# Column numbers of a one-hot compare read from a PSUM bank

**Trace summary.** How to read it: one execution, slowest core, us unless ns; L and a number is a source line. 1 busy time by engine, 2 the same in 40 slices (tenths; PEclk the granted TensorE clock), 3 DMA queues, 4 the chain that set the end, 5 groups by cost and what they waited for, 6 DMA issues and landing times.

```text
span 2922.3 us, 43047 instructions
## 1 busy us (share of the span) xinstructions
PE 2220.6 (76%) x12267; PEld 1950.5 (67%) x12267; DVE 1590.6 (54%) x4632; ACT 963.6 (33%) x2224; POOL 1814.9 (62%) x1667
## 2 busy tenths in 40 slices
PE   5767777878787787876777787877777878777787
PEld 4657666767676676766666676766676767676666
DVE  6546555556554554555554555555455555555545
ACT  4333333333332333333332333332333333333232
POOL 6766755666566565676566565666567566766653
PEclk7777877778786777887777787777777787887778
DMA  4332222233222222223222232222223222322222
GB/s 131 86 89 79 85 73 85 76 87 86 73 80 82 68 82 79 80 84 88 73 78 81 71 86 78 84 78 80 83 78 89 69 85 80 87 82 79 85 75 50
DMA packets 106951, 237.02 MB, mean 81 GB/s; under 512 B 30580, under 2 KB 54176, under 8 KB 106926
## 3 DMA queue, kind: packets, MB, share of 16 engines
q0 software_dynamic: 79056, 215.91, 26.0%
q1 hardware_dynamic: 27870, 20.81, 2.4%
HBM read 230.13 MB, written 6.62 MB: 81 GB/s over the span
## 4 chain that ended last, share of the span: by engine, by line
PE 45%; issue 21%; another core or an unknown queue 14%; DVE 11%; ACT 4%; POOL 3%; DMA 2%; DVEq 1%; ACTq 1%; POOLq 0%; SPq 0%
PE ps_a L832 29%; PE ps_z L801 10%; PE ps_z L803 5%; DVE lo L639 4%; ACT hi L732 3%; POOL rows L451 3%; DVE onehot L635 3%; DMA rows<-in_x,idx 1%; DVE a_lo L609 1%; ACTq L332 1%; PE ps_m L785 1%; DVEq L332 0%; DVE z L589 0%; ACT a_hi L706 0%
## 5 line engine op out<-in xcount | busy, mean ns | idle before, releaser
L451 POOL DMA_INDIRECT rows<-in_x,idx x1646 | 1812.0, 1101 | 1076.7 <-issue 448.9
L832 PE MATMUL ps_a<-onehot,hi 128*128 128x192 f32 (+4 forms) x4410 | 1218.5, 320 | 396.2 <-issue 202.0
L639 DVE SCALAR_TENSOR_TENSOR lo<-rows,meta,hi 128x256 fp32r<-128x256 f32 x1715 | 816.7, 476 | 966.1 <-ACT hi L732 788.6
L832 PE MATMUL ps_a<-onehot,lo 128*128 128x192 f32 (+4 forms) x4410 | 1218.9, 320 | 145.8 <-issue 143.6
L832 PEld LDWEIGHTS ps_a<-onehot,hi 128*128 128x128 f32 x4410 | 922.0, 227 | 580.1 <-issue 262.4
L832 PEld LDWEIGHTS ps_a<-onehot,lo 128*128 128x128 f32 x4410 | 930.5, 230 | 163.4 <-issue 162.7
L801 PE MATMUL ps_z<-w_parts,a_hi 128*128 128x512 f32 x1568 | 763.7, 489 | 85.7 <-issue 71.8
L732 ACT ACTIVATE hi<-rows,meta 128x256 fp32r<-128x256 f32 x1715 | 738.6, 503 | 251.3 <-DMA rows<-in_x,idx 150.4
L706 ACT ACTIVATE a_hi<-ps_a 128x512 fp32r<-128x512 f32 x392 | 212.8, 595 | 1368.4 <-PE ps_a L832 719.1
L635 DVE TENSOR_SCALAR onehot<-col_iota,key 128x256 fp32r<-128x256 f32 (+4 forms) x1715 | 603.3, 352 | 45.9 <-PE ps_a L832 29.8
L803 PE MATMUL ps_z<-w_parts,a_lo 128*128 128x256 f32 x1568 | 499.7, 319 | 53.9 <-issue 52.0
(11 more groups left out here) (55 smaller groups left out, 196.1 us busy)
## 6 DMA issues: line engine op xcount, KB each, us to landing
rows<-in_x,idx POOLq DMA_INDIRECT x1646
xr<-in_x SPq DMA_DIRECT2D x48, 128.0 KB
out<-z_out SPq DMA_DIRECT2D x48, 128.0 KB
w_raw<-in_L_gnn_weight SPq DMA_DIRECT2D x16, 256.0 KB
raw<-in_src SPq DMA_DIRECT2D x48, 17.5 KB
raw<-in_dst SPq DMA_DIRECT2D x48, 17.5 KB
raw<-in_edge_type SPq DMA_DIRECT2D x48, 17.5 KB
raw<-in_edge_weight SPq DMA_DIRECT2D x48, 17.5 KB
```

What stands on the lines that cost most here:

```text
L451: pool.indirect_dma_start(rows[:, rows_slot(b, t), :], None, x, bass.IndirectOffsetOnAxis(ap=idx[:, b[1] % 2, t:t + 1], axis=0), bounds_ch ...
L639: dve.scalar_tensor_tensor(out=lo[:, slot, :], in0=rows[:, rows_slot(b, t), :], scalar=meta[:, b[1] % 2, 3, t:t + 1], in1=hi[:, slot, :].b ...
L832: ins = pe.matmul(ps_a[:, g % OPEN, h, (begin - g * GN) * R:(stop - g * GN) * R], part[:, slot, h * P:(h + 1) * P], onehot[:, slot, (begin ...
```

**Old kernel.**

- median of 3 runs: 2938.13 us (2904.69 to 2948.24)
- profiled execution: 2924.17 us, span 2922.3 us
- PE, matmuls: 2220.6 us, 76%
- PEld, weight loads: 1950.5 us, 67%
- POOL: 1814.9 us, 62%
- DVE: 1590.6 us, 54%
- ACT: 963.6 us, 33%
- granted TensorE clock, mean: 0.774 of full speed

**Task.**

```python
transformed = jnp.einsum('ni,rio->rno', h, weight)
msg = transformed[rel_type, src] * norm
out = jax.ops.segment_sum(msg, dst, num_segments=h.shape[0])
...
x = _layernorm(x + _L0_gnn_ref(x, L0_gnn_weight, edge_weight1, src, dst, edge_type_16), axis=-1)
```

**Patch.** The bank `ps_f` goes: its small results (sample counts, turned first edges, hits, total) move to the upper half of `ps_m`, the bank of the edge transposes. The freed bank holds a copy of `col_iota`, made once, and the one-hot compare reads it instead of the copy in SBUF. The conversion of raw edges to floats goes from VectorE to ScalarE. TensorE gets waits so that the parts of the shared bank aren't written while another is in use.

```diff
-    FIRST_AT, TOTAL_AT, HITS_AT = 64, 256, 300
+    FIRST_AT, TOTAL_AT, HITS_AT = 64, 160, 192
...
-        ps_f = ctx.enter_context(nc.psum_tensor("ps_f", [P, 512], F32))
+        ps_i = ctx.enter_context(nc.psum_tensor("ps_i", [P, 512], F32))
...
+        ps_f = ps_m[:, 256:512]
+        iota = ps_i[:, 0:WMAX]
...
-            def split_edges(b):
-                wait(dve, edges_in, b, 64, 64)
-                wait(dve, edges_turned, b, 1, 0)
-                dve.tensor_copy(raw_f[:, :, :], raw[:, 0:3, :]).then_inc(edges_converted, 1)
...
-                        if t == prepare(b)[0]:
-                            next_edges(split_edges, b)
...
-                        dve.tensor_scalar(onehot[:, slot, 0:(end - first) * R], col_iota[:, 0:(end - first) * R],
+                        dve.tensor_scalar(onehot[:, slot, 0:(end - first) * R], iota[:, 0:(end - first) * R],
                                           key[:, b[1] % 2, t:t + 1], None, ALU.is_equal).then_inc(tile_parts_made, 1)
...
-            split_edges((None, 0))
...
+            dve.tensor_copy(iota, col_iota[:, :]).then_inc(columns_made, 1)
             keys((None, 0))
+            dve.wait_ge(columns_made, 3)
...
+            def convert_edges(b):
+                wait(act, edges_in, b, 64, 64)
+                wait(act, edges_turned, b, 1, 0)
+                act.activation(raw_f[:, :, :], raw[:, 0:3, :], ACT.Copy).then_inc(edges_converted, 1)
...
+                        if t == prepare(b)[0]:
+                            next_edges(convert_edges, b)
...
+            convert_edges((None, 0))
             copy_edges((None, 0))
...
+                pe.wait_ge(edges_copied, 1)
                 pe.wait_ge(samples_compared, SC)
...
                 wait(pe, edges_copied, b, 1, 0)
+                if b[0] is None and b[1] == 1:
+                    pe.wait_ge(first_edges_ready, 1)
+                wait(pe, optional_hits_ready, b, 1, -1)
```

**Outcome.** Slower: a run takes 1.2% more time than it did.

The kernel after took 2958.19 us (median of 10 runs, 2945.99 to 2976.42) against 2928.91 us (10 runs) for the kernel before on the same chip: ratio 1.0119, 95% interval 1.0078 to 1.016. (Ratios are taken from the single runs of both kernels, not from the two medians, whose quotient is 1.010.) That is slower by 1.2%, within the stated range, and on the other side of the forecast.

What follows compares the result with a forecast made beforehand. TensorE was taken to set the pace, waiting mostly at restarts after ScalarE empties a group. Terms -30 us (gathers) and +20 us (compare) summed to -10 us: 2928 us, within 2870 to 2985.

Steps and rivals of the forecast that it cites:

- 20 us lost to the slower compare: Compare ahead of the second tile after each restart, up to four a block: 29 us at most, 20 counted.
- 30 us won by freer gathers: Of the 150 us that `hi` waits for gathered rows, 30 us counted as saved time.
- nothing for the conversion that moves to ScalarE: Converting raw edges moves 0.38 us a block from VectorE to less busy ScalarE; claimed to cost nothing.
- about 250 were expected: Extra VectorE time over 1715 compares at 0.15 us each, about 250 us, most of it in idle time.
- most of 169: GpSimd gather time above 998 ns each, two long gathers a block and smaller rises: 169 us, would mostly vanish.
- The rival that was named: Each compare also delays twelve tiles a block within runs by 0.15 us: 88 us, 3025 us; slower by over 2% got 0.15.

Runs made afterwards that it cites:

- later comparison: The whole change run again, unchanged, against the kernel before on chip B: medians 3015.92 against 2970.68 us, ratio 1.017 (1.012 to 1.022, six runs).

**Why the prediction was wrong.**

The forecast was 2928 us, 10 us faster than 2938: 20 us lost to the slower compare, 30 us won by freer gathers, and nothing for the conversion that moves to ScalarE. Measured on one chip, the kernel went from 2928.91 to 2958.19 us, ratio 1.0119 (1.0078 to 1.016), and in a later comparison by 1.017.

- **The main cause: the compare from PSUM and the conversion on ScalarE together.** With the shared bank and the compare from PSUM, but the conversion left on VectorE, the kernel took 1.0016 times the kernel before (0.9988 to 1.0044); with the conversion moved alone 1.0011 (0.9977 to 1.0045); with both 1.017 (1.012 to 1.022). The first of these ran on another chip than the last two; on its own chip both parts, with the conversion two tiles later, took 1.0097 (1.0056 to 1.0139). The step that failed is "VectorE to ScalarE, which is less busy: nothing", a term that was added as if it stood alone. ScalarE was free enough: a constant tile converted there as well, with the real conversion on VectorE, gave 1.0025 (0.9983 to 1.0066). But the forecast priced each part in the schedule of the kernel before, and the two parts change that schedule. Whether it takes the compare's slowness or the earlier gathers that come with reading PSUM is open: no run joined an equally slow compare on SBUF with the conversion on ScalarE.
- **How they act together is not shown.** What goes with the loss is the place of TensorE's slow stretch, in which its instructions start about 0.7 us apart and the trace names no engine that it waits for. With both parts it lies on the first tiles of a block, where the next block's edges are transposed. There, at the third tile, TensorE is 10.4 to 12.0 us behind VectorE in the four traces with the compare from PSUM and the real conversion on ScalarE (1.007 to 1.017), and 0.8 to 5.5 us in all others (0.998 to 1.0045). Eleven single traces show this tie, by a measure chosen with them at hand; no run put the stretch there by other means. How the two parts bring it there is open, too: giving VectorE a piece of work of the same size back left 1.0072 (1.003 to 1.0114), and converting two tiles later left 1.0097.
- **The compare's own cost was sized nearly right, and by itself it is off the path.** It was forecast to slow by about 0.15 us at 256 columns from the rate of operations with a PSUM operand; it went from 351 to 473 ns, 0.12 us, and VectorE's compares took 204 us more in all, where about 250 were expected. The 20 us of it that were put on the path aren't there: a compare on SBUF with a second operand, as slow (470 ns on average), left the time at 0.998 (0.995 to 1.001). The rate is as the Trainium skill has it ("VectorE: DVE Perf Modes", section "Why PSUM operands drop a tier"): an fp32 operation with a PSUM operand runs one element a cycle, since the doubled mode wants two read ports on SBUF. The trace agrees with 1.04 against 0.50 ns a column.
- **The long gathers vanished as forecast, and it bought nothing.** Of the gathers, 110 had taken over 1.5 us and 4 did after, but the small rises grew from 36 to 77 us, so GpSimd's gather time fell by 89 us (1812.0 to 1722.9) instead of most of 169. ScalarE's wait for gathered rows fell by 117 us, from 150.4 to 33.7 us; the 30 us that were counted for it as time aren't there. With the compare from PSUM and the conversion on VectorE that wait was 38.6 us, and the time stayed at 1.0016. With the slow compare on SBUF the gathers rose to 1252 ns and that wait to 494.8 us, and the time stayed at 0.998. So this wait isn't on the path. What follows it on ScalarE is a longer one, ahead of the next group's emptying (in the kernel after 603.6 us put down to TensorE, and 679.5 us to a releaser that the trace doesn't name).
- **The rival that was named**, a delay of every tile within the runs (put at 3025 us; its 88 us on 2938 make 3026), isn't it either: the slow compare is complete in two kernels that lost nothing (1.0016 and 0.998).

In the page the loss is not a longer wait: TensorE's busy time grew by 42.9 us, from 2220.6 to 2263.5, and the rest of the span shrank by 6.4 us. The granted clock fell from 0.774 to 0.766, so more matmuls fell to the lower of its two levels (1.2 and 2.4 GHz): 3816 of 12267 began there, against 3495. In the kernel before, matmuls of 192 columns started 0.214 us apart at the lower level and 0.112 us at the upper one, so 321 more are an estimated 33 of the 42.9 us. But this growth isn't the loss. The compare from PSUM with the conversion on VectorE, which lost nothing, had TensorE busy for 2270.3 us, 71.9 us more than with the shared bank alone on the same chip, and 3761 matmuls at the lower level against 3356; the rest of its span was 55.0 us shorter. And the slow compare on SBUF had a granted clock of 0.758 and no loss.

**What to carry to other kernels.**

When one engine works through a queue that never quite empties, the price of a part can't be read as its duration times its visits: here two moves that each showed no cost cost 1 to 2% together, so time the whole and each part. A wait that shrinks by 117 us says nothing of the time until it is known what ends the next wait of the same engine; here a kernel with that wait three times as long was as fast. Before work is moved off an engine because another is less busy, look where it shifts the stalls of the engine that sets the pace; here such a shift went with the loss, though the runs don't show that it makes it. And a busy time that grows beside a loss isn't its cause until a kernel without the loss has been looked at.

**What the runs showed of the hardware.**

- TensorE's slow stretch. Windows of the whole change (the later comparison): busy us and count of each engine, PEclk the granted clock, then DMA share and GB/s:

```profile
1151.00:1161.00 10.00, 10.00 (x74) 9.54 (x74) 9.77 (x26) 4.80 (x11) 6.86 (x7) 1.00 0.23 66
1161.00:1174.00 13.00, 6.29 (x26) 5.13 (x26) 2.17 (x7) 0.00 (x0) 8.68 (x9) 0.65 0.34 101
```

  At the full clock (2.4 GHz) TensorE ran 74 matmuls in 10 us without a pause, and then 26 in 13 us, with starts at steps of about 0.7 us or twice that, and VectorE ahead of it (by 11.2 us at the third tile, the median over the blocks). Within those 13 us the granted clock fell to its lower level (1.2 GHz): the mean is 0.65. In the kernel before, 555 gaps between successive starts on TensorE's queue and array are 0.64 to 0.76 us long, 390 us in all; in the whole change 531, 372 us, in the first comparison and 662, 467 us, in the later one; with the conversion left on VectorE, which lost nothing, 608, 430 us. So their number doesn't go with the loss. The Trainium skill ("Runtime: NRT & Kernel Launch", section "Instruction fetch mechanics") has the sequencer refill its instructions through a DMA queue of its own, and calls this mostly hidden; that these pauses are such refills is a guess that no run here shows.
- What holds up gathers. They took 1101 ns with the compare on SBUF (351 ns at 256 columns), 1047 with the compare from PSUM, and 1252 with a compare of two SBUF operands. So it isn't only the fast form that holds them up. The Trainium skill ("GPSIMD Engine Reference", section "1. Specifications") says that GpSimd shares its SBUF interfaces with VectorE and contends with instructions of two SBUF inputs as well as with the two-port mode; the trace agrees with 1252 and 1101 ns.
- The kernel before took 2929 us in the first comparison and 2965 to 2973 us on the two chips of the later runs, as much apart as the change moves it: only a ratio to the kernel before on the same chip can be used.
